# GpSimd makes z row by row with two per-partition scalars

### What does this kernel compute?

```python
def _L0_conv_ref(m, msa_mask, ln_w, ln_b, wq, wk, wv, wg, bg, wo, bo):
    mu = jnp.mean(m, axis=-1, keepdims=True)
    var = jnp.mean(jnp.square(m - mu), axis=-1, keepdims=True)
    m_norm = (m - mu) * jax.lax.rsqrt(var + EPS) * ln_w + ln_b
    q = _to_heads(m_norm @ wq.T, B, s, i, h, d)
    ...
    attn = jax.nn.softmax(logits, axis=-1)
    o = jnp.einsum('bihqk,bihkd->bihqd', attn, v)
    o = o * gate * mv
    ...
    o = o @ wo.T + bo
...
x = x + _L0_conv_ref(_gn(x), ...)
```

### What was edited?

The mean is negated into `row_minus`, a one-element product (`pool_carrier`) follows the wait, and z is made by four `tensor_scalar` instructions, one for each row of 256, that add `row_minus` and multiply by `row_rstd`, both one scalar for each partition. Both old passes over four rows, with their operands spread along the row, go; the semaphore counts follow.

```diff
+            nc.gpsimd.memset(minus_one[:, :], -1.0)
...
             def make_z(pair):
                 pool.wait_ge(s_row_stats, pair + 1)
                 nc.gpsimd.tensor_tensor(row_rstd[:, :], row_mv[:, :, 1], ln_eps[:, :], ALU.add).then_inc(s_row_rstd, 1)
-                pool.wait_ge(s_row_rstd, 2 * pair + 1)
+                pool.wait_ge(s_row_rstd, 3 * pair + 1)
                 nc.gpsimd.tensor_tensor(row_rstd[:, :], row_rstd[:, :], minus_half[:, :], ALU.pow)\
                          .then_inc(s_row_rstd, 1)
-                pool.wait_ge(s_row_rstd, 2 * pair + 2)
-                rows = [P, NQ * 2, C]
-                nc.gpsimd.tensor_tensor(xn[:, :, :], xn[:, :, :], row_mv[:, :, 0:1].to_broadcast(rows), ALU.subtract)\
-                         .then_inc(s_z, 1)
-                pool.wait_ge(s_z, 2 * pair + 1)
-                nc.gpsimd.tensor_tensor(xn[:, :, :], xn[:, :, :], row_rstd[:, :].unsqueeze(2).to_broadcast(rows), ALU.mult)\
-                         .then_inc(s_z, 1)
+                nc.gpsimd.tensor_tensor(row_minus[:, :], row_mv[:, :, 0], minus_one[:, :], ALU.mult)\
+                         .then_inc(s_row_rstd, 1)
+                pool.wait_ge(s_row_rstd, 3 * pair + 3)
+                nc.gpsimd.tensor_tensor(pool_carrier[:, :], minus_one[:, 0:1], minus_one[:, 0:1], ALU.mult)
+                for r in range(NQ * 2):
+                    last = nc.gpsimd.tensor_scalar(xn[:, r, :], xn[:, r, :], row_minus[:, r:r + 1], row_rstd[:, r:r + 1],
+                                                   ALU.add, ALU.mult)
+                last.then_inc(s_z, 1)
...
                 if kind == "zt":
-                    pe.wait_ge(s_z, 2 * at + 2)
+                    pe.wait_ge(s_z, at + 1)
```

More of the change, by code:

```diff
@@ L66, in build_msa @@
         minus_half = sb("minus_half", [P, 4])
+        minus_one = sb("minus_one", [P, 4])
+        pool_carrier = sb("pool_carrier", [P, 1])
+        row_minus = sb("row_minus", [P, 4])
         ln_eps = sb("ln_eps", [P, 4])
```

### What does the profiler show before the change?

How to read it: one execution, slowest core, us unless ns; L and a number is a source line. 1 busy time by engine, 2 the same in 40 slices (tenths; PEclk the granted TensorE clock), 3 DMA queues, 4 the chain that set the end, 5 groups by cost and what they waited for, 6 DMA issues and landing times.

```text
span 4252.5 us, 104616 instructions
## 1 busy us (share of the span) xinstructions
PE 3860.5 (91%) x36896; PEld 3217.0 (76%) x36896; DVE 3117.6 (73%) x5327; ACT 1822.0 (43%) x2305; POOL 3406.5 (80%) x1937
## 2 busy tenths in 40 slices
PE   0039999999999999999999999999999999999997
PEld 0037888888888888888888888888888888888886
DVE  7946777777777777777777777777777777777775
ACT  0014444444444444444444444444444444444443
POOL 0037888888888888888888888888888888888886
PEclk6569999999999999999999999999999999999998
DMA  7826666666666666667666666666666666666664
GB/s 302 353 68 162 169 184 170 182 170 182 175 177 180 173 182 171 185 168 185 167 185 169 185 169 181 176 178 179 173 182 172 186 169 185 169 184 170 185 165 123
DMA packets 439286, 764.39 MB, mean 180 GB/s; under 512 B 69452, under 2 KB 108492, under 8 KB 437196
## 3 DMA queue, kind: packets, MB, share of 16 engines
q1 hardware_dynamic: 394200, 742.98, 63.2%
q10 hardware_dynamic: 45056, 21.00, 1.8%
HBM read 272.70 MB, written 84.16 MB: 84 GB/s over the span
## 4 chain that ended last, share of the span: by engine, by line
PE 28%; SPq 19%; issue 16%; POOL 14%; DMA 12%; DVE 9%; ACTq 1%; ACT 1%; POOLq 0%; DVEq 0%
SPq L244 11%; PE psum L788 9%; SPq L252 6%; PE psum L836 6%; PE psum L849 5%; DMA rsum_all<-rsum_rows 5%; DMA qs<-shift 4%; POOL key_sums L399 4%; POOL xn L356 3%; PE psum L809 3%; PE psum L799 2%; POOL og L387 2%; POOL og_lo L391 2%; DMA xs<-in_x_dram 2%; POOL xn L350 2%
## 5 line engine op out<-in xcount | busy, mean ns | idle before, releaser
L614 DVE TENSOR_REDUCE neg_max<-psum 128x4 f32<-128x1024 f32 x1024 | 1251.1, 1222 | 150.6 <-PE psum L836 131.5
L453 ACT ACTIVATE probs<-psum 128x1024 f32<-128x1024 f32 x1024 | 1048.3, 1024 | 677.6 <-PE psum L849 676.6
L399 POOL TENSOR_TENSOR key_sums<-probs 128x1024 f32<-128x1024 f32 x512 | 1220.7, 2394 | 24.9 <-ACT probs L453 22.3
L836 PE MATMUL psum<-ks,qs 97*128 97x256 f32 x4096 | 697.6, 293 | 68.0 <-DVE neg_max L614 59.5
L849 PE MATMUL psum<-qs,ks 99*128 99x256 f32 x4096 | 682.2, 289 | 40.7 <-DMA qs<-shift 34.8
L836 PEld LDWEIGHTS psum<-ks,qs 97*128 97x128 f32 x4096 | 576.1, 190 | 162.1 <-DVE neg_max L614 125.2
L849 PEld LDWEIGHTS psum<-qs,ks 99*128 99x128 f32 x4096 | 560.2, 190 | 87.8 <-DMA qs<-shift 61.6
L469 ACT ACTIVATE og_hi<-og 128x512 fp32r<-128x512 f32 x256 | 161.7, 632 | 1031.5 <-POOL og L387 1031.5
L864 PE MATMUL psum<-probs,v 128*32 128x256 f32 x8192 | 496.8, 383 | 1.2 <-issue 1.2
L379 POOL TENSOR_TENSOR xb<-xb,bo_row 128x1024 f32<-128x1024 f32 x128 | 307.6, 2403 | 224.1 <-DMA xb<-in_x_dram 224.1
L391 POOL TENSOR_TENSOR og_lo<-og,og_hi 128x512 fp32r<-128x512 f32 x256 | 327.7, 1280 | 189.9 <-ACT og_hi L469 189.9
(11 more groups left out here) (127 smaller groups left out, 8112.1 us busy)
## 6 DMA issues: line engine op xcount, KB each, us to landing
qs<-stage_q SPq DMA_DIRECT2D x1536, 128.0 KB, 2.4
ks<-stage_k SPq DMA_DIRECT2D x1536, 128.0 KB, 3.0
xs<-in_x_dram SPq DMA_DIRECT2D x16, 4096.0 KB, 12.3
xt<-in_x_dram SPq DMA_DIRECT2D x128, 512.0 KB, 4.1
xb<-in_x_dram SPq DMA_DIRECT2D x128, 512.0 KB, 3.6
rsum_all<-rsum_rows SPq DMA_DIRECT2D x256, 256.0 KB, 3.0
out_dram<-xb SPq DMA_DIRECT2D x128, 512.0 KB, 2.9
rsum_rows<-rsum ACTq DMA_DIRECT2D x256, 64.0 KB, 2.3
```

What stands on the lines that cost most here:

```text
L399: nc.gpsimd.tensor_tensor(key_sums[:, m, :, :], probs[:, m, 0, :, :], probs[:, m, 1, :, :], ALU.add)\
L453: nc.scalar.activation(probs[:, unit // 2, unit % 2, :, :].rearrange("p g q -> p (g q)"), st_psum.rearrange("p b n -> p (b n)"), ACT.Exp). ...
L614: nc.vector.tensor_reduce(dst, sm_psum.rearrange("p h (q k) -> p h q k", q=NQ), X, ALU.max, negate=True)\
L836: last = nc.tensor.matmul(sm_psum[:, h, q * S:(q + 1) * S], qs[par][0:ROWS_MAX, head, col * S + q * P:col * S + (q + 1) * P], ks[par][0:RO ...
```

### How fast was the old version?

| | us |
|---|---|
| median of 3 runs | 4246.94 (4246.87 to 4248.51) |
| profiled execution, its own time | 4254.26 |
| its span | 4252.5 |
| PE busy | 3860.5 (91%) |
| POOL busy | 3406.5 (80%) |
| DVE busy | 3117.6 (73%) |
| ACT busy | 1822.0 (43%) |

### What was expected?

TensorE, busy almost without gaps, was taken as the bound; of some 165 us saved on GpSimd over 128 pairs, about 5 us would reach the end, giving 4242 us, 8 in 10 between 4228 and 4254.

### What happened to the run time?

Change in run time: +0.67%.

| | before | after |
|---|---|---|
| median, us | 4247.73 (4246.87 to 4253.01, 4 runs) | 4276.69 (4272.9 to 4282.04, 4 runs) |
| span of the profiled execution, us | 4252.5 | 4274.5 |
| PE busy, us | 3860.5 | 3859.8 |
| POOL busy, us | 3406.5 | 3252.5 |
| queue q1, share of the 16 engines' span | 63.2% | 65.6% |

The ratio is 1.0067, 95% interval [1.0052, 1.0082]: the kernel became slower by some 29 us, although GpSimd has 154 us less to do. The table's last row is worked out from the packet records of the two traces, over the packets of that size that start between 400 and 3,900 us.

What follows compares the result with a forecast made beforehand.

Steps and rivals of the forecast that it cites:

- GpSimd's saving: In z on GpSimd: 0.4 to 0.75 us a row, likeliest 0.55; z about 2.55 us, 1.3 us less per pair.
- The saving doesn't reach the end, as GpSimd only waits longer behind z: Behind z: key sums are already in time for TensorE, and GpSimd reaches the addition on xb earlier and waits longer.
- the addition on xb: Next GpSimd step feeding the critical part after the key sums; said to wait 1.41 us for its load.
- About 5 us of gain from late key sums and the first two z: Late key sums give up to 6 us, each of the first two unhidden z 1.3 us or so; about 5 together.
- The way to slower, rows of 1.2 us: Rival in z: scalars fetched anew, z grows 1.3 us, outruns key sums' 0.5 us; about 4310 us; slower by over 0.2%: 0.13.
- the opening one: First step, at TensorE: it is busy almost without gaps, so what matters is whether z's length reaches its waits.

### Why was the prediction wrong?

The forecast was 4242 us, between 4228 and 4254, and the changed kernel took 4276.69 us.

The main cause of the outcome is the address of the tensors behind three small new ones. The change declares `minus_one`, `pool_carrier` and `row_minus` ahead of the large tensors; they move the stacks `qs` and `ks`, and the tiles that are copied into them, by 96 bytes, from 128 to 224 past a 256-byte boundary, and the copies into the stacks take longer. With z in its two old passes (the old z) and the three tensors only declared, the kernel took 4276.51 us, 1.0064 [1.0047, 1.0081] of before: the whole loss. With z made row by row (the new z) and the three behind everything else it took 4249.1 us, 0.9993 [0.9984, 1.0003].

- *GpSimd's saving* (a row 0.55 us, z 2.55 us in place of 3.83, some 165 us in all): right. A row took 0.56 us, z 2.59 us, and GpSimd was busy 154 us less.
- *The saving doesn't reach the end, as GpSimd only waits longer behind z*: right in substance. With all tensors at their old addresses GpSimd waited 116.3 us for exponentials and 109.0 us for the load of the reciprocals, against 0.2 and 75.6 us before, in 3,500 us. So the saving was gone ahead of the addition on xb, whose wait the forecast had named and which did not grow (196.3 and 196.5 us). The forecast missed that the second key sum would come to wait for its exponentials.
- *About 5 us of gain from late key sums and the first two z*: not found, but not excluded. The last interval above allows between 7 us less and 1 us more. TensorE's wait for the key sums, in 3,500 us, was 4.8 us before and 5.0 us after the change; with the new z and the old addresses it was 3.1 us, so this part of the gain was small.
- *The way to slower, rows of 1.2 us*: not what happened, as a row took 0.56 us; the change was slower for a reason that the forecast didn't have. Its sum doesn't come out either: 1.3 us of growth less 0.5 us to spare is 0.8 us a pair, not 0.5.
- *The step that failed* is the opening one, that only z's length can reach a wait of TensorE. The sum had terms for instructions alone and none for the memory that the change declares. In its place: the 2,048-byte packets took 126.3 ns on average in place of 120.7, and in 3,500 us TensorE's wait for the row of maxima to land in its stack went from 29.1 to 48.3 us: 19.2 us of the 29 us that were lost. The old z with the three tensors only declared showed the same, with 126.0 ns and 44.6 us. TensorE's wait for VectorE's maxima grew too, from 45.1 to 51.0 us, but it was 49.7 us with the old z and an unused tensor of 128 bytes, which was faster than before (4230.62 us); so it doesn't explain the loss.

The direction is in the Trainium skill: DMA: Bandwidth & Descriptors, section How a descriptor splits into AXI transactions, says that a descriptor which doesn't start on a 256-byte boundary starts its first transaction at the boundary below, and that the bytes in between cost beats of 32 bytes though unused. By that page of the Trainium skill 2,048 bytes that start 0, 128, 192 and 224 past a boundary are 64, 68, 70 and 71 beats (an estimate). The order agrees with the old z at these four addresses (unused tensors of 128, 0, 64 and 96 bytes ahead of the stacks): the means of all 2,048-byte packets were 118.0, 120.7, 124.8 and 126.0 ns. Some 40% of those are loads and stores of other tiles. Of packets that start while copies into one stack and no others but the short rows of maxima are under way, the means were 139, 140, 147 and 149 ns for `qs` and 136, 140, 148 and 150 ns for `ks`. From first to last that is 7% and 10%, near the 11% of the beats; but from 0 to 128 it is only 1 to 2%, where the beats grow by 6%.

What stays open: whether the source in the staging tile or the target in the stack is the one that counts, since both moved together in every run. The rows of maxima, in packets of 1,024 bytes, hint at the target: they took 54.7 ns before, 55.9 with their source moved by 96 bytes and the stacks in place, and 60.6 with both moved; but the longer copies beside them may have slowed them too. Open is also which boundary counts, since the best place, byte 46080, is a multiple of 512 and 1,024 as well as of 256, and no run tells these apart; and why an unused tensor of 64 bytes cost as much time (4275.78 us) as the three of 96 (4276.51 us), though the packets differ by 1.2 ns; TensorE's wait for the row of maxima was alike too, 45.1 and 44.6 us.

### What carries over to other kernels?

Where large tiles are filled by transfers, a small tensor declared ahead of them is part of the change: look at where the tiles start (here modulo 256 bytes) before and after, and declare new small tensors behind the large ones, or pad. When packets and bytes are equal and the queue's share of a longer span still rises, ask for addresses before instructions, and declare the new memory alone in the old kernel: one run tells the two apart. An engine that waits for other engines and transfers behind the shortened work gives its saving back as waiting.

### What did the runs show of the hardware?

- Copies within SBUF in packets of 2,048 bytes depend on where their tiles start: with staging tiles and stacks on a 256-byte boundary the kernel took 4230.62 us with the old z and 4226.4 us with the new, 128 past it 4249 to 4250 us, 192 and 224 past it 4276 to 4277 us. One unused tensor of 128 bytes made the kernel before 0.5% faster (0.9948 [0.9931, 0.9964]).
- Loads and stores of x and of the reciprocals showed none of that when only their tiles in SBUF, and what else lies behind the stacks, moved by 96 bytes (1.0003 [0.9993, 1.0012]).
- GpSimd's `tensor_scalar` with two per-partition scalars took 560 ns for 256 fp32 elements, so 2.24 us for four rows, where one `tensor_tensor` of 1,024 elements with a spread second operand took 1.90 us: both operations, in four instructions, cost 1.2 times one such pass.
